# Edge ranks taken by predicated copies instead of products summed on TensorE; 192 columns of edges scattered, 208 permuted

### What is the reference?

```python
agg = jax.ops.segment_sum(msgs, edge_row, num_segments=N_NODES)
...
edge_index = jnp.stack([src, dst])
x = x + _L0_gnn_ref(_layernorm(x, axis=-1), L0_gnn_W, L0_gnn_bias, src, dst, edge_weight)
x = x + _L0_ffn_ref(_layernorm(x, axis=-1)[None], L0_ffn_router_w, L0_ffn_w1, L0_ffn_b1, L0_ffn_w2, L0_ffn_b2)[0]
x = x + _L1_gnn_ref(_layernorm(x, axis=-1), edge_index, edge_weight, ...)
x = x + _L1_ffn_ref(_layernorm(x, axis=-1)[None], L1_ffn_Wr, ...)[0]
```

### Which lines change?

Instead of a product of slot and one-hot and a sum over all buckets on TensorE, VectorE copies each bucket's slots out of PSUM into one of two accumulators (even and odd buckets) only where the bucket's one-hot, read as uint16, isn't zero. The accumulators are set to zero once and added together at the end of each pass. The slots' PSUM ring has 4 banks instead of 2. The room of the products (`part`) goes, so GpSimd's two settings of A_hot to zero split 18,750 elements per partition as 8750 and 10000 (before 7086 and 11664). Of the 400 columns 192 are scattered and 208 permuted (before 208 and 192).

```diff
@@ -54,9 +55,9 @@
 
 
 FIRST, COLD, HOTTER, BOTH, ANY, PAIRS_FIRST = range(6)
-SCATTERED = 208
+SCATTERED = 192
 SORTED = ((0, SCATTERED), (SCATTERED, EJ))
-PARTS = 4
+RANK_BANKS = 4
 HALF = 64
 RANKED = HALF + EB
 UNITS = EB // 2
@@ -490,12 +491,11 @@
         slot_i, low_i = sb("slot_i", [P, EJ], int32), sb("low_i", [P, EJ], int32)
         bucket = sb("bucket", [P, EJ], fp16)
         hot_room = pg.A[:].rearrange("p d n -> p (d n)")
-        widest = max(b - a for a, b in SORTED)
-        at_part = EB * EJ // 2
-        lent = at_part + PARTS * 2 * widest
-        oh = hot_room[:, 0:at_part].bitcast(fp16).rearrange("p (b j) -> p b j", b=EB)
+        lent = EB * EJ // 2
+        oh = hot_room[:, 0:lent].bitcast(fp16).rearrange("p (b j) -> p b j", b=EB)
+        inside = hot_room[:, 0:lent].bitcast(uint16).rearrange("p (b j) -> p b j", b=EB)
+        ranks = sb("ranks", [P, 2, EJ])
         perm_room = sb("permute_room", [128, 6 * PERMUTED + PR * 128 + 2 * EDGE_PAD])
-        part = hot_room[:, at_part:lent].rearrange("p (r u j) -> p r u j", r=PARTS, u=2)
         counts, upto = sb("column_counts", [RANKED, EJ]), sb("counts_upto", [RANKED, EJ])
         base_i, half_i = sb("base_i", [RANKED, EJ], int32), sb("half_i", [RANKED, EJ], int32)
         base16 = sb("base16", [RANKED, EJ], fp16)
@@ -523,19 +523,15 @@
         staged = [sem(f"staged{h}") for h in range(2)]
         wiped = pg.arrivals(16, 16)
         scat = pg.arrivals(16, 16 * (SCATTERED // 16))
-        s_part, s_red, s_later, s_own = (sem(n) for n in ("parts", "reduced", "later", "owners"))
+        s_took, s_later, s_own = (sem(n) for n in ("ranks_taken", "later", "owners"))
         s_zero, s_bias = sem("hot_zeroed"), sem("biased")
         norm = FirstNorm(pg, ctx, W, pg.H, eps)
         s_count, s_base, s_pre = (sem(n) for n in ("counts", "bases", "prefixes"))
-        reduced = lambda q: pg.ps[0:P, 6 + q, 0:SORTED[q][1] - SORTED[q][0]]
         column_counts = pg.ps[0:RANKED, 7, 0:EJ]
 
         def prefix(n):
             wide = SORTED[n // UNITS][1] - SORTED[n // UNITS][0]
-            return pg.ps[0:P, 4 + n % 2, 0:2 * wide].rearrange("p (u j) -> p u j", u=2)
-
-        def part_of(n):
-            return part[:, n % PARTS, :, 0:SORTED[n // UNITS][1] - SORTED[n // UNITS][0]]
+            return pg.ps[0:P, 4 + n % RANK_BANKS, 0:2 * wide].rearrange("p (u j) -> p u j", u=2)
 
         def onehots(n):
             first, end = SORTED[n // UNITS]
@@ -613,7 +609,7 @@
                             g.indirect_dma_start(
                                 pg.pay_dram, bass.IndirectOffsetOnAxis(ap=idx_st[:, h, k:k + 1], axis=0),
                                 pay_st[:, h, k, :], None).then_inc(scat[8 * h + k].sem, 16)
-                pool.wait_ge(s_red, 2 * UNITS)
+                pool.wait_ge(s_took, 2 * EB)
                 g.memset(hot_room[:, 0:lent], 0.0).then_inc(s_zero, 1)
                 pool.wait_ge(s_zero, 2)
 
@@ -634,6 +630,7 @@
                 step(v.tensor_copy(pay[:, :, 2], dst_i[:]))
                 step(v.tensor_copy(pay[:, :, 1], slot_f[:]))
                 step(v.memset(pay[:, :, 3], 0.0))
+                step(v.memset(ranks[:], 0.0))
 
                 step(v.tensor_scalar(slot_i[:], src_f[:], 1.0 / P, None, ALU.mult))
                 step(v.tensor_copy(blk[:], slot_i[:]))
@@ -671,11 +668,13 @@
                         if n == UNITS + NORM_AT:
                             norm.reciprocals(dve, step)
                         dve.wait_ge(s_pre, n + 1)
-                        if n >= PARTS:
-                            dve.wait_ge(s_red, n - PARTS + 1)
-                        v.tensor_tensor(part_of(n), prefix(n), onehots(n), ALU.mult).then_inc(s_part, 1)
-                    dve.wait_ge(s_red, (q + 1) * UNITS)
-                    step(v.tensor_copy(slot_i[:, c], reduced(q)))
+                        for u in range(2):
+                            b = n % UNITS * 2 + u
+                            if b >= 2:
+                                dve.wait_ge(s_took, q * EB + b - 1)
+                            v.copy_predicated(ranks[:, u, c], inside[:, b, c], prefix(n)[:, u, :]).then_inc(s_took, 1)
+                    dve.wait_ge(s_took, (q + 1) * EB)
+                    step(v.tensor_tensor(slot_i[:, c], ranks[:, 0, c], ranks[:, 1, c], ALU.add))
                     step(v.tensor_scalar(low_i[:, c], slot_i[:, c], SLOT - 1, None, ALU.bitwise_and))
                     step(v.tensor_scalar(slot_i[:, c], slot_i[:, c], 7, None, ALU.arith_shift_right))
                     step(v.tensor_copy(slot_f[:, c], slot_i[:, c]))
@@ -732,8 +731,8 @@
 
                 def rank(n):
                     first, end = SORTED[n // UNITS]
-                    if n >= 2:
-                        pe.wait_ge(s_part, n - 1)
+                    if n >= RANK_BANKS:
+                        pe.wait_ge(s_took, 2 * (n - RANK_BANKS + 1))
                     nc.tensor.matmul(prefix(n), tri16[:], onehots(n), start=True, stop=False)
                     for u in range(2):
                         b = n % UNITS * 2 + u
@@ -741,20 +740,8 @@
                                                 base16[:, first:end], start=False, stop=(u == 1))
                     last.then_inc(s_pre, 1)
 
-                def summed(n):
-                    pe.wait_ge(s_part, n + 1)
-                    for u in range(2):
-                        last = nc.tensor.matmul(reduced(n // UNITS), pg.ident[0:P, 0:P], part_of(n)[:, u, :],
-                                                start=(n % UNITS == 0 and u == 0),
-                                                stop=(n % UNITS == UNITS - 1 and u == 1))
-                    last.then_inc(s_red, 1)
-
-                rank(0)
-                rank(1)
                 for n in range(2 * UNITS):
-                    if n + 2 < 2 * UNITS:
-                        rank(n + 2)
-                    summed(n)
+                    rank(n)
                     if n >= UNITS + NORM_AT:
                         norm.tensor(pe, (ld_w, 32), n - UNITS - NORM_AT)
                 for t in range(UNITS - NORM_AT, NT + 1):
```

More of the change, by code:

```diff
@@ L24 @@
 int32 = mybir.dt.int32
+uint16 = mybir.dt.uint16
 ALU = mybir.AluOpType
```

### What did one profiled run look like?

The page is one execution under the profiler, slowest core; times in us unless marked ns, Lnnn a source line. Parts: engine busy times, 40 slices in busy tenths (PEclk is TensorE's granted clock), DMA queues, the critical chain, the costliest instruction groups (busy, mean ns, idle before and its releaser), DMA issues. The chain is left out here.

```text
span 2898.5 us, 53146 instructions
## 1 busy us (share of the span) xinstructions
PE 2406.3 (83%) x14994; PEld 2179.1 (75%) x14994; DVE 1283.3 (44%) x3653; ACT 968.6 (33%) x2654; POOL 1301.5 (45%) x1358
## 2 busy tenths in 40 slices
PE   5899769999995976677757877577775899999999
PEld 4799769999885863577636776367773799999988
DVE  6499866666534435344343334433434532111121
ACT  3588678788401224100031000210002423333322
POOL 2777755555200435577724777237772011111041
PEclk9999989999995998899978999689997699999999
DMA  3200032222112983433314333133332369999922
GB/s 75 49 4 3 19 84 72 76 73 79 33 23 72 326 271 105 117 105 104 105 23 117 104 105 105 29 107 105 105 105 40 91 213 326 328 326 327 304 80 61
DMA packets 240384, 347.60 MB, mean 120 GB/s; under 512 B 57527, under 2 KB 189576, under 8 KB 239880
## 3 DMA queue, kind: packets, MB, share of 16 engines
q1 hardware_dynamic: 176406, 195.94, 20.9%
q0 software_dynamic: 60608, 146.96, 19.0%
q10 hardware_dynamic: 3250, 3.20, 0.4%
HBM read 306.74 MB, written 38.72 MB: 119 GB/s over the span
## 5 line engine op out<-in xcount | busy, mean ns | idle before, releaser
L840 POOL DMA_INDIRECT z_or_messages<-h_rows,agg_idx x672 | 637.8, 949 | 315.7 <-issue 191.0
L871 PE MATMUL ps<-z_or_messages 128*128 128x125 f32 x2688 | 382.3, 303 | 196.2 <-DMA z_or_messages<-h_rows,agg_idx 142.9
L871 PEld LDWEIGHTS ps<-z_or_messages 128*128 128x128 f32 x2688 | 361.7, 215 | 218.6 <-issue 148.7
L813 ACT CAST agg_idx<-slots 128x4 int32 x232 | 45.5, 196 | 937.1 <-PE ps L871 458.6
L1501 POOL DMA_INDIRECT moe_room<-h_rows,moe_inverse x112 | 105.8, 945 | 555.5 <-PE ps L1591 391.7
L898 DVE TENSOR_TENSOR h_features<-h_features,ps 128x250 f32 x336 | 139.1, 414 | 398.5 <-PE ps L871 323.8
L997 PEld LDWEIGHTS ps<-hot_sources,hot_targets 128*125 128x125 f32 x2688 | 302.7, 189 | 3.3
L997 PE MATMUL ps<-hot_sources,hot_targets 128*125 128x125 f32 x2688 | 302.8, 272 | 0.0
L840 POOL DMA_INDIRECT agg_room<-h_rows,agg_idx x224 | 212.6, 949 | 166.4 <-ACT agg_key L814 102.1
L1760 ACT ACTIVATE moe_room<-ps,moe_b 128x128 f32<-128x128 f32 x560 | 162.7, 367 | 365.8 <-PE ps L1603 365.8
L1603 PE MATMUL ps<-moe_room 128*128 128x128 f32 x2240 | 273.3, 278 | 6.6 <-issue 5.8
(11 more groups left out here) (311 smaller groups left out, 3569.7 us busy)
## 6 DMA issues: line engine op xcount, KB each, us to landing
moe_room<-in_L_ffn_W1p_dram SPq DMA_DIRECT2D x56, 1024.0 KB, 6.7
moe_room<-in_L_ffn_W2p_dram SPq DMA_DIRECT2D x56, 1024.0 KB, 7.7
moe_room<-in_L_ffn_w_dram SPq DMA_DIRECT2D x112, 256.0 KB, 4.8
expert_out<-moe_room SPq DMA_DIRECT2D x112, 128.0 KB, 5.6
z_or_messages<-h_rows,agg_idx POOLq DMA_INDIRECT x672, 2.8
h_rows<-moe_xn SPq DMA_DIRECT2D x10, 625.0 KB
h_rows<-layer_rows SPq DMA_DIRECT2D x48, 128.0 KB, 1.7
agg_room<-h_rows,agg_idx POOLq DMA_INDIRECT x224, 2.8
```

Source lines behind the costliest of these rows:

```text
L840: self.pg.nc.gpsimd.indirect_dma_start(self.G[:, k, :], None, self.pg.H, bass.IndirectOffsetOnAxis(ap=self.idx[:, k:k + 1], axis=0)).then_ ...
L871: last = nc.tensor.matmul(out[:, c, :], self.G[:, k, c * 128:(c + 1) * 128], self.S[:, k, :], start=(u == 0), stop=(u == PAIR - 1))
```

### What were the times without the change?

| what | us |
|---|---|
| median time of 3 runs | 2901.22 |
| the profiled execution, span | 2898.5 |
| L604, GpSimd sets the rest of A_hot to zero (125x7086 f32): start, duration | 15.40, 6.06 |
| L649, VectorE makes the 50 one-hots (125x400 fp16): start, duration of all | 13.75, 16.31 |
| L676, first product of the first pass | 42.27 |
| L678, first sum leaves PSUM: start | 70.93 |
| L613, scatter: start of the first and of the last of 208 DMAs | 77.7, 348.4 |
| L676, first product of the second pass | 76.81 |
| L420, permutation begins on VectorE | 133.60 |
| L466, permuted result being unpacked: start | 346.55 |
| L714, bias added to X on VectorE: start, duration | 362.25, 6.83 |
| L475, last merge step: start, duration | 371.59, 1.20 |

### Faster or slower?

Slower: a run takes 0.9% more time than it did.

The kernel after the change takes 2928.34 us (median of 4 runs, 2925.42 to 2931.21) against 2902.12 us (2901.03 to 2905.21) for the kernel before: a ratio of 1.009, 95% interval 1.0075 to 1.0104. It is 26 us slower.

A forecast was written before the change was run, and what follows sets the result against it. The permutation on TensorE was taken to set the preparation's end. Earlier start -21.6, more columns +17.6, tail -8.3, memset in the loop +5 sum to -7.3 us, giving 2894 us, range 2888 to 2900 us.

The forecast's parts named there:

- the preparation: Stage that ends when both scatter and permutation are in; before the change they end almost together; forecast 7.3 us shorter.
- The rank passes: VectorE's two passes ahead of the permutation: first about 17.5 us instead of 27, second 1.55 us a unit instead of 2.09.
- a second-pass unit: One of 21 units in the second rank pass: about 1.55 us instead of 2.09, saving 11 us in all.
- The scatter: Column DMAs in the preparation: start some 10 us earlier, lose 16 columns (21 us), end near 319 us.
- The permutation's loop: TensorE's loop over permuted columns, without gaps at 1.10 us a column: 16 more cost 17.6 us; it sets the end.
- GpSimd's second memset: Moves from the tail into the permutation's loop: of its new 8.4 us four buffers absorb some 3, so 5 come back.
- The tail behind the permutation: End of the preparation, where a tiny VectorE operation waited 8.6 us for GpSimd's second memset: 8.3 us leave it.
- The sum of the preparation: All terms up to the preparation's end: -21.6 + 17.6 - 8.3 + 5 = -7.3 us.
- The way to the slower side that I named: Copy of 192 costs 0.59 us: first pass 29.5 us, permutation 14 us later, about 2908 us; slower by over 0.2%: 0.08.
- the first pass: First of the two rank passes, at 1.08 us a unit before the change: about 17.5 us instead of 27.

### Why was the prediction wrong?

I forecast 2894 us, 7 us less than before; it took 2928.34 us, 26 us more. The main cause of the outcome is where VectorE's program came to lie, which isn't in the forecast at all. The change puts 54 more VectorE instructions ahead of the loop of the next stage, the aggregation over nodes. That loop is passed through eight times, and four of the passes have nothing to do. Moved by 54 places, the loop's code has to be fetched again in each pass, and each empty pass, with no engine at work meanwhile, takes 9.53 us instead of 0.78: four times 8.75 us are 35.0 us. That the last instruction, the branch back, has come to lie behind an edge between two fetched blocks is read from the 2.3 to 2.6 us between it and the instruction ahead of it, 0.1 us before the change. With one VectorE instruction less and the rest of the change in place the kernel took 2892.41 us, and the wait fell from 42.2 to 7.3 us. The kernel before took 2901.60 us with 53 idle instructions added and 2939.52 us with 54.

Step by step:

- The step that failed: the forecast adds up only the preparation, up to the last merge, and puts everything behind it at no change, without a reason. The work there did stay the same: the aggregation took 407.0 us after 407.6. The stretch between it and the next block didn't: TensorE waited 42.2 us instead of 6.9. In the trace before, these 6.9 us held 2.88 us of VectorE's work and then only branches of its empty passes, and the forecast has no term for them.
- The rank passes. I put a predicated copy of 192 elements at 0.35 us and the permutation's start 21.6 us earlier. A copy took 0.27 us, a second-pass unit 1.46 us (forecast 1.55), and the permutation began 26.7 us earlier. Mechanism right, gain 5 us too small. The scatter began 12.8 us earlier (forecast 10) and was over at 315.68 us (forecast near 319), so that the permutation set the end, as forecast.
- The permutation's loop. I forecast 17.6 us for 16 more columns, and 5 us for GpSimd's second memset, which now falls into the loop: 8.4 us, of which four buffers were to absorb some 3. From start to unpacking it took 241.7 us instead of 213.0, so 28.8 us more. TensorE waited 7.08 us for the masks that VectorE couldn't make beside the 8.45 us memset, so the buffers absorbed only 1.4, and 2.1 us elsewhere as before. Its products took 231.7 us, where the old pace gives 210.0 x 208 / 192 = 227.5 us. That is 4 us more, for which the forecast had no term. About 1 us of it is the clock, an estimate from windows shown below: 21 products took 4.00 us where the clock was low, and at the 76 in 10.00 us behind they would take 2.8. The rest stays open.
- The tail behind the permutation. I forecast 8.3 us less; from unpacking to the last merge it took 17.6 us instead of 26.2, so 8.7 us less.
- The sum of the preparation: -26.7 + 28.8 - 8.7 = -6.6 us, forecast -7.3. That the sum comes out so close is luck: a gain 5 us too small and a cost 6 us too small nearly cancel. The kernel with one VectorE instruction less shows what the change is worth where the loop lies well: 2892.41 us, ratio 0.9965 (0.9952 to 0.9978) to the kernel before on the same chip. That is close to the forecast 2894, and for the same lucky reason.
- The way to the slower side that I named, a predicated copy as dear as the product of 416 elements (0.59 us), did not come: it was 0.27 us. Its price was also summed too high: I gave 14 us, and the first pass, 50 copies at 0.59 us, 29.5 us instead of 17.5, accounts for 12. The kernel ended slower for a reason that I hadn't listed.

The memset's blocking in numbers: a VectorE operation on 125x400 elements that takes 0.51 us in the kernel before took 9.21 us after, from 13.56 to 22.77 us, and GpSimd's first memset stands in the trace from 15.01 to 22.52 us. The Trainium skill, "SBUF — State Buffer", section "SBUF: two separate sides", says that VectorE in its two-port modes and GpSimd take one pair of ports in turns, for a whole instruction, and that the loser waits. The ends agree with that, 0.25 us apart, and so did those of the operation of 8.60 us behind the second memset in the trace before (359.31 us, the memset's 359.15), on which the forecast for the tail rested. The recorded starts don't settle who came first: the operation's lies 1.45 us ahead of the memset's, and yet it was held; times on GpSimd are rough in the profile.

### What carries over to other kernels?

Before changing the number of instructions that an engine has ahead of a runtime loop, look at the ends of the loops: in this kernel, passes without work are where the fetching of code showed. In the trace this shows as a stretch in which all engines idle at a block's end, together with packets on the instruction queue and branches of one line several us apart. If a measured change contradicts its own stage's trace, add a few idle instructions at the engine's start, or take one away, and time it again before judging the change. And loop only as often as the data need, or leave the loop at the first empty pass: with 4 passes instead of 8 the kernel after took 2889.76 us, with its loop still in the bad place.

### What did the runs show of the hardware that I had not expected?

- One VectorE instruction, which does nothing and is executed once where the engine waits anyway, made a kernel of 2.9 ms slower by 38 us: 2901.60 us with 53 of them added to the kernel before, 2939.52 us with 54.
- VectorE's code came in packets of 8192 bytes. Where the target of a branch had to be fetched, the next instruction started 3.3 to 3.6 us later (780.5 after 776.9 us, 783.9 after 780.6), and where the program only ran on, from the increment to the branch behind it, 2.3 us later (786.2 after 783.9 us). The Trainium skill, "Runtime: NRT & Kernel Launch", section "Instruction fetch mechanics", speaks of blocks of 16 KiB, 256 instructions, two of them held. With one edge where the 54th added instruction found it and the others 256 instructions apart, 155 idle instructions added to the kernel after would put its loop into two blocks, with nothing to fetch again. That kernel fetched 63 packets from 400 to 760 us, and took 2917.71 us; here the measurement decides, and what the true rule is stays open.
- Fetching cost nothing that shows under work: the aggregation took 407.6 us in the kernel before, with nothing fetched for VectorE between 450 and 770 us, 407.0 us in the kernel after, with 15 packets there, and 407.4 us with the 155 instructions more, with 63 packets from 400 to 760 us.
- TensorE's clock fell at the start of the permutation, where it hadn't before. The windows of the kernel after, where the third value from the right is the granted clock:

```profile
109.00:113.00 4.00, 4.00 (x21) 4.00 (x21) 3.01 (x10) 3.03 (x11) 3.08 (x4) 0.65 0.17 39
113.00:123.00 10.00, 10.00 (x76) 10.00 (x75) 9.54 (x28) 8.88 (x28) 7.87 (x8) 1.00 0.05 5
```

And the same stage in the kernel before:

```profile
135.00:140.00 5.00, 4.94 (x36) 4.94 (x37) 5.00 (x18) 5.00 (x19) 4.17 (x3) 1.00 0.17 44
```

The clock is 0.65 from 109 to 113 us, so mostly at the lower of its levels (1.2 GHz), and back at 1.00 (2.4 GHz) behind; from 107 to 109 us TensorE had been busy for 0.61 us of 2. Before the change the permutation's first 5 us had 1.00, and TensorE had idled for the same 2.13 us ahead of its first product there; why the clock fell in one and not in the other isn't shown.
